# Last layer of a four-layer network: two stages made one pipeline, with fp32r up products

## What was changed

One stage `refine_phase` takes the place of both. In iteration i the engines work on group i (experts), i + 1 (evidence, router) and i + 2 (norm, projections, scores), interleaved; the loop has two iterations of filling. `nx` and `ev` become small rings. The up products become `product3`: `nx`, `ev` and the up weights are split into fp32r high and low parts on VectorE/ScalarE and GpSimd, and the up banks go from three to two. On the chip, once, 0.5 `e_w2` times `out_w` is built (`w2ow`), so the down products yield the projected output, and the transpose, the `ow` product, its copy and the transpose back are gone. The gate is computed per batch, tokens on partitions. The router's products have tokens on partitions too. The final add of x moves to GpSimd. The context is read in place instead of by a DMA copy per group.

TensorE's order in iteration i is: up(i, 0), transpose_weights(i + 1), up(i, 1), evidence(i + 1), up(i, 2), transpose_xn(i + 2), up(i, 3), router(i + 1), project_keys(i + 2), up(i, 4), project_queries(i + 2), up(i, 5), project_values(i + 2), up(i, 6), scores(i + 2), gate(i), down(i, 0) to down(i, 3). In the diff the first loop is VectorE's, `hidden` and the calls after it are ScalarE's, and the rest is TensorE's.

```diff
-        evidence_phase(nc, r, st)
-        expert_phase(nc, r, st, io)
+        refine_phase(nc, r, io, True)
...
+            for i in range(-3, NG):
+                if there(i + 3):
+                    statistics(i + 3)
...
+                if split and there(i + 1):
+                    evidence_high(i + 1)
+                if there(i + 3):
+                    apply(i + 3)
+                if there(i + 1):
+                    router_difference(i + 1)
+                if split and there(i + 2):
+                    normalised_high(i + 2)
+                if there(i + 2):
+                    values_out(i + 2)
+                    difference(i + 2)
...
+                if there(i):
+                    gate_bias(i)
+                    route(i, 0)
+                    route(i, 1)
+                if there(i + 2):
+                    softmax(i + 2)
+                if there(i):
+                    route(i, 2)
+                    route(i, 3)
+                if there(i + 1):
+                    router_softmax(i + 1)
+                if there(i):
+                    gated(i)
...
+            def hidden(g, k):
...
+                for b in range(G):
+                    at = G * g + b
+                    last = nc.scalar.activation(
+                        out[:, b * T:(b + 1) * T], u_ps[:, (NK * g + k) % 2, b * T:(b + 1) * T], ACT.Silu,
+                        bias=anchor[:, 2 * E if k == 0 else k - 1, at:at + 1])
+                last.then_inc(s_hid, 1)
...
+                    hidden(i, 6)
+                if new:
+                    exponentials(i + 2)
+                if mid:
+                    router_exponentials(i + 1)
+                if now:
+                    gate(i)
...
+            def router(g):
...
+                for b in range(G):
+                    nc.tensor.matmul(g_ps[:, b * E:(b + 1) * E], nx[:, g % NXB, b * T:(b + 1) * T], r.W("rw", 0, E),
+                                     start=True, stop=False)
+                    last = nc.tensor.matmul(g_ps[:, b * E:(b + 1) * E], ev[:, g % 2, b * T:(b + 1) * T],
+                                            r.W("rw", E, E), start=False, stop=True)
...
+            def up(g, k):
...
+                after(pe, s_hid, n - 1)
+                bank = u_ps[:, n % 2, :]
...
+                product3(nc, bank, [w1s[:, p, a:a + C] for p in range(2)],
+                         [nxs[:, g % 3, p, :] for p in range(2)], stop=False)
...
+                product3(nc, bank, [w1s[:, p, a + d:a + d + C] for p in range(2)],
+                         [evs[:, g % 2, p, :] for p in range(2)], start=False).then_inc(s_up, 1)
...
+            def gate(g):
+                after(pe, s_rl, min(g + 2, NG))
+                pe.wait_ge(s_hid, NK * g + 1)
+                for b in range(G):
+                    last = nc.tensor.matmul(g_ps[:, b * C:(b + 1) * C], g1[:, b * T:(b + 1) * T], r.W("g2"),
+                                            start=True, stop=True)
...
+            def down(g, b):
...
+                after(pe, s_eo, m - 1)
+                for k in range(2 * E):
+                    if b == 0:
+                        pe.wait_ge(s_hid, NK * g + 2 + k)
+                    last = nc.tensor.matmul(e_ps[:, b % 2, k // 2 * C:(k // 2 + 1) * C], hid[:, k, b * T:(b + 1) * T],
+                                            w2ow[:, k, :], start=(k % 2 == 0), stop=(k % 2 == 1))
...
+            for i in range(-2, NG):
+                now, mid, new = there(i), there(i + 1), there(i + 2)
+                if now:
+                    up(i, 0)
+                if mid:
+                    transpose_weights(i + 1)
+                if now:
+                    up(i, 1)
+                if mid:
+                    evidence(i + 1)
...
```

More of the change, by code:

```diff
@@ L1937, in sem @@
             return nc.alloc_semaphore(tag + name)
+        r.w3 = sb("weights3", [C, sum(W3_WIDTH.values())])
+        w1s = sb("w1s", [C, 2, NU], F32R) if split else None
+        w2ow = sb("w2ow", [C, 2 * E, C])
+        b2bc, b2t = sb("b2bc", [C, E, C]), sb("b2t", [T, E, C])
+        obh, g2b = sb("obh", [T, C]), sb("g2b", [T, C])
+        anchor = sb("anchor", [C, NK, B])
+        ones, diag, arb = sb("ones", [E, T]), sb("diag", [E, B, E]), sb("arb", [T, B, E])
         stats, mv = sb("stats", [T, G, 6]), sb("mv", [T, G, 2])
@@ L1946, in evidence_phase @@
         pT = sb("pT", [S, GT])
[L1947 to L1953, removed]
@@ L1961, in evidence_phase @@
-        block = ctx.enter_context(nc.Block())
[L1963 to L1972, removed]
+        rl, rmx, rdif, rexp = sb("rl", [T, G, E]), sb("rmx", [T, G]), sb("rdif", [T, G, E]), sb("rexp", [T, G, E])
@@ new lines, in refine_phase @@
+        u_ps, e_ps = ps("u", [C, 2, BANK]), ps("e", [T, 2, BANK])
+        s_w3, s_rows, s_const = sem("w3"), sem("rows"), sem("const")
+        s_w1hi, s_w1lo = sem("w1hi"), sem("w1lo")
+        s_b2bc, s_diag, s_prep, s_anchor, s_w2ow, s_b2t, s_arb = (
+            sem(n) for n in ("b2bc", "diag", "prep", "anchor", "w2ow", "b2t", "arb"))
+        s_stats, s_mv, s_var, s_rstd, s_xn = sem("stats"), sem("mv"), sem("var"), sem("rstd"), sem("xn")
+        s_xT, s_nx, s_kps, s_kT, s_qps, s_qT, s_vps, s_v = (
+            sem(n) for n in ("xT", "nx", "kps", "kT", "qps", "qT", "vps", "v"))
@@ L1974, in by_batch, with there @@
+        s_dps, s_eo, s_acc, s_routed, s_d, s_y = (sem(n) for n in ("dps", "eo", "acc", "routed", "d", "y"))
+        s_store = [sem("store0"), sem("store1")]
+        block = ctx.enter_context(nc.Block())
+        out_v = io["out"].rearrange("b t c -> t b c")
+        def there(g):
+            return 0 <= g < NG
         def by_batch(ap, n):
@@ new lines, in output @@
+            def output(g):
+                p = g % 2
+                after(pool, s_store[p], 16 * (g - p))
+                pool.wait_ge(s_d, g + 1)
+                nc.gpsimd.tensor_tensor(y[:, p], routed[:, p], r.x[:, G * g:G * g + G, :], ALU.add).then_inc(s_y, 1)
+            for i in range(-3, NG + 1):
+                if there(i - 1):
+                    output(i - 1)
+                if there(i + 3):
+                    rstd_of(i + 3)
+                if i == -3:
+                    prepare()
+                if split and there(i + 1):
+                    evidence_low(i + 1)
+                if split and there(i + 2):
+                    normalised_low(i + 2)
+                if split and i == -2:
+                    weights_low()
@@ L2026, in values_out @@
                                       ).then_inc(s_v, 1)
[L2028 to L2084, removed]
+            def difference(g):
+                dve.wait_ge(s_scores, g + 1)
+                nc.vector.tensor_reduce(mx[:, :], by_batch(s_ps[:, 0:K4], S), AX.X, ALU.max).then_inc(s_max, 1)
+                dve.wait_ge(s_max, g + 1)
+                nc.vector.tensor_tensor(by_batch(dif[:, :], S), by_batch(s_ps[:, 0:K4], S),
+                                        spread(mx[:, :], S), ALU.subtract).then_inc(s_dif, 1)
@@ new lines, in softmax @@
+            def softmax(g):
+                dve.wait_ge(s_exp, g + 1)
+                nc.vector.tensor_reduce(den[:, :], by_batch(prob[:, :], S), AX.X, ALU.add).then_inc(s_den, 1)
+                dve.wait_ge(s_den, g + 1)
+                nc.vector.reciprocal(rden[:, :], den[:, :]).then_inc(s_rden, 1)
+                dve.wait_ge(s_rden, g + 1)
+                after(dve, s_tps, g)
+                nc.vector.tensor_tensor(by_batch(pn[:, :], S), by_batch(prob[:, :], S),
+                                        spread(rden[:, :], S), ALU.mult).then_inc(s_pn, 1)
@@ new lines, in prepare, with prepared @@
+            def prepare():
+                nc.vector.tensor_tensor(
+                    diag[:, :, :], r.anchor_rt[:, :].rearrange("e (b a) -> e b a", a=1).broadcast_to([E, B, E]),
+                    r.ident[0:E, 0:E].rearrange("e (a k) -> e a k", a=1).broadcast_to([E, B, E]), ALU.mult
+                    ).then_inc(s_diag, 1)
+            def prepared():
+                dve.wait_ge(s_prep, 1)
+                for k in range(NK):
+                    bias = r.bcol("e1", k) if k < 2 * E else r.bcol("g1")
+                    last = nc.vector.tensor_scalar(anchor[:, k, :], e_ps[:, 0, k * B:(k + 1) * B], bias, None, ALU.add)
+                last.then_inc(s_anchor, 1)
+                dve.wait_ge(s_const, 2)
+                nc.vector.scalar_tensor_tensor(
+                    b2t[:, :, :], e_ps[:, 1, 0:E * C].rearrange("t (e c) -> t e c", e=E), 0.5,
+                    obh[:, :].rearrange("t (a c) -> t a c", a=1).broadcast_to([T, E, C]), ALU.mult, ALU.add
+                    ).then_inc(s_b2t, 1)
+                nc.vector.tensor_copy(arb[:, :, :], by_batch(g_ps[:, 0:B * E], E)).then_inc(s_arb, 1)
@@ new lines, in gate_bias, with route @@
+            def gate_bias(g):
+                after(dve, s_d, g)
+                if g == 0:
+                    dve.wait_ge(s_rows, 32)
+                dve.wait_ge(s_gps, g + 1)
```

(250 more changed lines are left out.)

397 lines of the change are left out of this document (98 added, 299 removed), and 2 rows, old and new, of the table B_WIDTH.

## The program it belongs to

```python
nx = _layer_norm(x, ln_gamma, ln_beta)
q = nx @ Wq; k = prototype_bank @ Wk; v = prototype_bank @ Wv      # bank: 77 rows a batch
weights = softmax(einsum('bth,bph->btp', q, k) * H ** (-0.5))
evidence = einsum('btp,bph->bth', weights, v)
combined = concatenate([nx, evidence, anchor], axis=-1)            # anchor: one row a batch
router_probs = softmax(combined @ router_W + router_b)
h = silu(einsum('btc,ecr->bter', combined, e_w1) + e_b1)
expert_out = einsum('bter,erh->bteh', h, e_w2) + e_b2
routed = sum(expert_out * router_probs[..., None], axis=-2)
g = sigmoid(silu(combined @ gate_w1 + gate_b1) @ gate_w2 + gate_b2)
return x + g * (routed @ out_w + out_b)
```

## The kernel as it stood

| what | us |
|---|---|
| median of 3 runs | 3732.76 (3729.45 to 3732.94) |
| the profiled execution's own time | 3741.61 |
| its span in the profile | 3739.8 |
| first instruction of the evidence stage | at 3232.2 |
| first matmul of the expert stage | at 3402.1 |
| last stores issued | at 3736.2 |
| TensorE busy over the span | 3195.6 (85%) |
| VectorE / ScalarE / GpSimd busy over the span | 2793.5 / 2150.2 / 1145.0 |
| one table load of ScalarE, at the first Silu of the expert stage | 1.28 |

### One profiled run, no edit

The page is one execution under the profiler, slowest core; times in us unless marked ns, Lnnn a source line. Parts: engine busy times, 40 slices in busy tenths (PEclk is TensorE's granted clock), DMA queues, the critical chain, the costliest instruction groups (busy, mean ns, idle before and its releaser), DMA issues. The chain is left out here.

```text
span 3739.8 us, 93756 instructions
## 1 busy us (share of the span) xinstructions
PE 3195.6 (85%) x31675; PEld 2019.2 (54%) x31675; DVE 2793.5 (75%) x12629; ACT 2150.2 (57%) x5106; POOL 1145.0 (31%) x1498
## 2 busy tenths in 40 slices
PE   3999967777777779799999988699999987788999
PEld 2455434444444457466666655466666655555665
DVE  5677769999999978488877749588877749773333
ACT  1566645555565557377766646367776646433443
POOL 2000036666666656311121215411112205310000
PEclk9999978888887889699999969799999979999999
DMA  4000000000000000244444410144444410000000
GB/s 126 12 13 13 13 9 8 6 8 8 8 8 7 5 1 1 61 103 104 108 103 103 104 25 1 44 101 106 107 104 102 105 40 1 28 18 10 14 15 15
DMA packets 137582, 165.41 MB, mean 44 GB/s; under 512 B 40982, under 2 KB 87574, under 8 KB 136726
## 3 DMA queue, kind: packets, MB, share of 16 engines
q1 hardware_dynamic: 116342, 124.21, 13.3%
q0 software_dynamic: 12160, 26.04, 3.0%
q10 hardware_dynamic: 8608, 9.18, 1.0%
HBM read 13.87 MB, written 4.19 MB: 5 GB/s over the span
## 5 line engine op out<-in xcount | busy, mean ns | idle before, releaser
L1253 ACT ACTIVATE attn_pT<-attn_t 128x512 f32<-128x512 f32 (+1 forms) x1024 | 556.2, 597 | 336.7 <-PE attn_t L1509 336.3
L1370 DVE TENSOR_REDUCE attn_mx<-attn_s 128x4 f32<-128x512 f32 (+1 forms) x1024 | 549.0, 577 | 154.4 <-PE attn_s L1494 153.1
L636 ACT ACTIVATE topk_prob<-topk_s,topk_nmx 128x77 f32<-128x77 f32 x1024 | 249.3, 327 | 315.5 <-POOL topk_nmx L532 211.5
L1494 PEld LDWEIGHTS attn_s<-packed_keys,packed_queries 32*128 32x128 f32 x4096 | 282.8, 193 | 164.6 <-DVE attn_mx L1370 96.8
L1494 PE MATMUL attn_s<-packed_keys,packed_queries 32*128 32x128 f32 (+1 forms) x4096 | 348.1, 291 | 14.1 <-DVE attn_mx L1370 6.4
L1175 POOL DMA_DIRECT2D packed_queries<-attn_om x256 | 142.7, 558 | 665.3 <-ACT attn_om L1246 661.4
L1534 PE MATMUL attn_o<-attn_pT,attn_vp 128*18 128x128 f32 (+1 forms) x8192 | 337.7, 285 | 0.0
L538 POOL TENSOR_SCALAR topk_mask<-topk_work 128x308 f32<-128x308 f32 x256 | 253.2, 989 | 226.1 <-DVE topk_work L779 224.1
L1509 PE MATMUL attn_t<-packed_queries,packed_keys 32*128 32x128 f32 (+1 forms) x4096 | 305.9, 268 | 1.8 <-ACT attn_pT L1253 1.8
L927 PE MATMUL topk_t<-ident,topk_prob 128*77 128x128 f32 x1024 | 190.0, 317 | 134.6 <-POOL topk_prob L542 134.2
L927 PEld LDWEIGHTS topk_t<-ident,topk_prob 128*77 128x77 f32 x1024 | 143.1, 174 | 245.6 <-issue 140.2
(11 more groups left out here) (289 smaller groups left out, 7477.6 us busy)
## 6 DMA issues: line engine op xcount, KB each, us to landing
packed_queries<-attn_qT SPq DMA_DIRECT2D x720, 64.0 KB, 2.2
packed_keys<-attn_kT SPq DMA_DIRECT2D x384, 64.0 KB, 2.1
packed_queries<-attn_om POOLq DMA_DIRECT2D x256, 64.0 KB, 2.3
packed_queries<-zero_rows SPq DMA_DIRECT2D x120, 128.0 KB, 2.7
packed_keys<-attn_kT SPq DMA_DIRECT2D x384, 39.0 KB, 2.1
kbd<-window_kT SPq DMA_DIRECT2D x512, 8.0 KB
kbd<-topk_kT SPq DMA_DIRECT2D x512, 4.8 KB
weights<-in_weights ACTq DMA_DIRECT2D x1, 3524.5 KB, 14.6
```

The costliest lines, as they stand in the source:

```text
L636: last = nc.scalar.activation(prob[:, u % 4, h * keys:(h + 1) * keys], s_ps[:, u % 2, h * keys:(h + 1) * keys], ACT.Exp, scale=SCALE, bias ...
L1253: nc.scalar.activation(pT[0:keys, c % 2, h, :], t_ps[0:keys, h, :], ACT.Exp, scale=SCALE).then_inc(s_exp, 1)
L1370: nc.vector.tensor_reduce(mx[:, (c // 2) % 2, 2 * k + h, :], sc, AX.X, ALU.max).then_inc(s_max, 1)
L1494: last = nc.tensor.matmul(s_ps[:, h, k * KW:(k + 1) * KW], r.qp[32 * j:32 * j + 32, buf, k, b * T:(b + 1) * T], r.kp[32 * j:32 * j + 32, b ...
```

## Expected

TensorE was taken to set the pace: iterations 332 us, last two 35, filling 27, tail 9, stalls 8, together 411 us from 3232 on against 508 before, giving 3636, lowered to 3632 us; 8 in 10 between 3605 and 3665.

## Measured

The edit saved 2.6% of the run time.

The kernel takes 3630.35 us (four runs, 3624.4 to 3648.85) against 3731.57 us before: ratio 0.9737, 95% interval 0.9715 to 0.976. The change is faster, by 101 us.

What follows compares the result with a forecast made beforehand.

Steps and rivals of the forecast that it cites:

- TensorE paces the merged loop: Merged loop: TensorE, if dense, sets the pace at about 23.7 us an iteration; VectorE some 17, ScalarE 15, GpSimd 5.
- 1.8 us a group: Expert stage, TensorE's list: the output projection (0.86 us) and eight transposes (about 0.95 us) go from each group.
- the way to a slower kernel: Merged loop: engines wait for each other in a ring, 31 us an iteration, about 3750 us; chance of slower 0.03.
- The sum: Last layer: full iterations 332, last two about 35, filling 27, tail 9, stalls 8, together 411 us against 508 before.
- An iteration: Merged loop: about 23.7 us if TensorE stays dense, fourteen full ones 332 us, with stalls of some 0.5 us each added.
- the evidence's share: Merged loop, TensorE: evidence keeps its 7.8 us or so a group, TensorE's busy time in the old evidence stage.
- the router's narrow products: Evidence part of the loop: they cost TensorE what the wide products and their transposes did.
- The down products: Experts' part of an iteration: they stay at 5.6 us of TensorE's time a group.
- The stalls at two up banks: Up products in the merged loop: TensorE stalls some 0.5 us an iteration, 8 us in all.
- The filling: Start of the merged loop in the last layer: filling takes 27 us.
- The last two iterations and the tail: End of the last layer: the last two iterations, with no evidence left, about 35 us, and the tail 9 us.
- The last 4 us that I took off: Whole kernel: 3636 us lowered to 3632 us in case passes run closer together.

## Review

### Why the prediction was right in its total, and where it was off

The forecast was 3632 us, the measurement 3630; that they came so close is in part luck, as two terms of the sum were off in opposite ways. The main cause of the 101 us is that in the last layer TensorE's instruction list sets the time, and that the change makes this list both shorter and free of gaps. What shows it:

- **TensorE paces the merged loop.** I had forecast this: dense TensorE against some 17 us of work an iteration on VectorE, 15 on ScalarE and 5 on GpSimd. In the changed kernel TensorE is busy 300.00 of 300.00 us over thirteen iterations, and the other three have 14.6, 14.1 and 4.8 us in each. Putting the up products alone back in fp32 brought the iteration from 22.9 to 25.0 us with TensorE still without a gap: a longer list is paid in full. fp32r, three passes of 0.23 us in place of two fp32 instructions of 0.43 us, is worth 33 us of the stage's 99 (441.6 against 408.3 us in the profiled executions; by the medians of the two kernels, 46 us).
- **The folded projection.** Leaving the projection and its transposes out of the kernel before, alone, saved 27 us (3735.3 to 3708.2), some 4.7 of them in the tail. I had reckoned 1.8 us a group for it; in the old loop it was 1.3, as these pieces had been hiding a wait of 0.46 us for the last Silu. In the changed kernel that wait doesn't show: the scores come in between, and the down products wait for one expert half at a time where the old ones waited for all six.
- **The gaps closed.** By subtraction some 39 us are left (99 - 33 - 27; 28 with the medians' 101 and 46) for running the evidence inside the expert loop, less the longer filling; TensorE had been idle 34 of 171 us in the old evidence stage. The timelines say much the same: a group's evidence took 9.21 us in a stage of its own and takes 6.9 us of the merged loop, 37 us over sixteen groups, a part of it the router's new form. That the interleaving, and not just the merged loop, closes them is shown directly: with the same instructions but the evidence pieces in one block ahead of the up products, the iteration took 31.1 us and the kernel 3756 us (one run), all of the gain lost and more. I had named 31 us an iteration and 3750 us as the way to a slower kernel, but by another mechanism, one PSUM bank less, table loads and VectorE's routing, so the like figures are chance.

The sum hit because the iterations were forecast too long, by some 17 us, and the filling too short, by 14:

- **An iteration: 23.7 us forecast and 0.5 of stalls, 22.9 measured.** The parts that I named add up to 23.9 us rather. The mis-sized term is the evidence's share, 7.8 us, which measured 6.9. I had taken TensorE's busy time in the old evidence stage for the cost of its matmuls, and the router's narrow products for as dear as the wide ones. But a matmul's recorded duration holds its latency: passes that start 0.23 us apart are recorded as 0.39 us each, so ahead of a gap the busy time counts more than the same piece costs when packed densely. And the router's products take 1.70 us where the wide ones took 1.72 and their transposes 0.33; how the 0.9 us divide between the two isn't shown in full. The down products were sized by their duration too: 5.6 us forecast, 5.28 from start to start. The Trainium skill, in "Perfetto Trace Analysis", section "Identifying the Most-Contended Engine", says that the matmul busy share is not a good measure of how close TensorE is to its roofline, because its instructions are pipelined; these numbers agree that it misleads, here on the high side. The stalls at two up banks didn't come: TensorE has no gap in these iterations. Each up product has a piece of evidence beside it, and ScalarE's 1.14 us Silu fits beside its 1.4 us. Fourteen iterations, from 3262.0 to 3584.6 us with 1.5 us of a first wait in them, are 322.6 us against 340.
- **The filling: 27 us forecast, 41.0 measured.** The forecast gives this term without a working, and nothing in it allows for a lower clock. TensorE's dense work of the layer before ends, it waits some 6 us for the barrier and the first norm, and then the filling runs at a granted clock of 0.54, that is nearly all at the lower level of 1.2 GHz. In the changed kernel with extra matmuls put in where TensorE would wait during the filling, the clock came up to 1.0, and the way from the first transpose to the first up product took 27.5 us in place of 36.9. The Trainium skill, in "TensorE: Matmul & The Clock Gate", section "What's actually happening", has the half clock as the default that activity releases; the run agrees.
- **The last two iterations and the tail** came out as forecast: 36 us (35) and 9 us (9). The last 4 us that I took off, for passes running closer together, have nothing behind them: passes start 0.23 us apart as before.

The sum is then 41.0 + 322.6 + 36 + 8.7 = 408 us, against 411 forecast for the stage.

What stays open: the 39 us of overlap are a difference of three measurements, not a run of their own, and the parts need not add up exactly. How much of the half clock's 9 us a better filling would bring in the total was not resolved: the extra matmuls held up the first transpose by some 5 us, so the filling shrank by 4.1 us (41.0 to 36.9), and the median time didn't move (3630.8 against 3630.4).

### What to carry to other kernels

Once one engine is busy without a gap, an iteration costs the sum of its start-to-start distances, and a change can be priced by the instruction. To get there, put a long independent product between any two steps of a dependent chain; the same list in chain order lost 126 us here (one run), partly through the clock. Price the filling of a pipeline apart, at the clock that the trace grants after a stage boundary, and don't take busy time of a gappy stretch for what its matmuls will cost in a dense one.

### What the runs showed that I had not expected

- Short gaps cost twice. With the evidence in one block, 2.9 us of waits an iteration lengthened it by 8.2 us: the granted clock fell from 1.00 to 0.84, and the same matmuls kept TensorE busy 28.2 us in place of 22.9. The old evidence stage, with TensorE idle 15% of its steady stretch, kept 1.00. Why the one fell and the other didn't isn't shown.
- VectorE slows beside GpSimd. The normalisation, 128x128 on VectorE, is 0.34 us at the median, but in the changed kernel it averages 0.53 us and reaches 1.30, where GpSimd's subtraction of the low part (1.27 us) runs at the same time. Of its 64, the 48 with GpSimd idle took at most 0.35 us, and the 16 that overlap a GpSimd instruction averaged 1.10. VectorE's timeline in the filling of the changed kernel, four normalisations:

```profile
3250.87 2.07 DVE L2094 TENSOR_SCALAR refine_xn<-x_res,refine_mv,refine_rstd 128x128 f32<-128x128 f32 x4
```

GpSimd's timeline at the same moment:

```profile
3251.03 1.30 POOL L2034 TENSOR_TENSOR refine_evs<-refine_ev,refine_evs 128x512 fp32r<-128x512 f32 x1 [2.67 <-DVE refine_evs L2100]
```

Four of them took 1.11 us at 3230.97, with GpSimd idle. With the up products back in fp32, and so without that subtraction, the longest was 0.65 us, the only one beside a GpSimd instruction. VectorE has room, and TensorE had no gap in these iterations, so the time didn't show it.
